# Attention heads in two row tiles of TensorE, with the row maxima taken 1024 columns at a time

## The diff under test

Even heads stay in rows 0 to 32, odd heads go to rows 64 to 96 (`ODD` = 64), so a pair of heads stands in the same columns of two row tiles. The products of the two heads of a pair are issued one behind the other, into two different PSUM banks. The maxima come in 6 groups of two banks (1024 columns) instead of 12 of one: one group in each unit, and one reduction each. In the loop a group waits for the reduction of the group before it; for the first sequence, banks 2 and 3 serve as a second pair. Every stack and every row of maxima is now moved by two DMAs, one for each row tile. The dense products between the first maxima and in the first two units are gone. The mask's and the weighing's access patterns follow the new order of the probabilities.

```diff
-MAXU = 3 * H // 4
+MAXU = 6
...
-        qs = sb("qs", [SROWS, STACKS, H, T], F16)
-        ks = sb("ks", [SROWS, STACKS, H, T], F16)
+        qs = sb("qs", [ODD + SROWS, STACKS, H // 2, T], F16)
+        ks = sb("ks", [ODD + SROWS, STACKS, H // 2, T], F16)
...
-        EX = [PS[:, 2 * n:2 * n + 2, :].rearrange("p a b -> p (a b)") for n in range(2)]
+        EX = [PS[:, 2 * n:2 * n + 2, 0:T + P] for n in range(2)]
...
+        def group_of(v):
+
+            half, r = v // 3, v % 3
+            return (4 * half + 2 * r, 1, T) if r < 2 else (4 * half, 0, P)
+
+        def max_banks(b, v):
+
+            first = 2 if b == 0 and v % 2 == 0 else 4
+            return PS[:, first:first + 2, :]
...
-                eng.dma_start((qs, ks)[n][DH * c:DH * c + DH, b % STACKS, :, :], parts[:, b % 2, n, part, :]).then_inc(
-                    stack_in[b % 2], 16)
+                for side in range(2):
+                    at = ODD * side + DH * c
+                    eng.dma_start((qs, ks)[n][at:at + DH, b % STACKS, :, :], parts[side::2, b % 2, n, part, :]).then_inc(
+                        stack_in[b % 2], 16)
...
-            eng.dma_start(qs[4 * DH:SROWS, b % STACKS, 8 * half:8 * half + 8, :], mneg[:, half, :]).then_inc(
-                m_in[half], 16)
+            for side in range(2):
+                eng.dma_start(qs[ODD * side + 4 * DH:ODD * side + SROWS, b % STACKS, 4 * half:4 * half + 4, :],
+                              mneg[side::2, half, :]).then_inc(m_in[half], 16)
...
             wait(pe, exp_ok, n - 1)
-            for j in range(2):
-                pe.matmul(EX[u % 2][:, T * j:T * j + T], ks[:, b % STACKS, 2 * u + j, 0:P],
-                          qs[:, b % STACKS, 2 * u + j, :], start=True, stop=True)
-            for j in range(2):
-                ins = pe.matmul(EX[u % 2][:, 2 * T + P * j:2 * T + P * j + P], ks[:, b % STACKS, 2 * u + j, P:T],
-                                qs[:, b % STACKS, 2 * u + j, P:T], start=True, stop=True)
+            if b == 0 and u == 1:
+                pe.wait_ge(max_ok, MAXU - 1)
+            for first, keys_of in ((0, slice(0, P)), (P, slice(P, T))):
+                for side in range(2):
+                    of = slice(ODD * side, ODD * side + SROWS)
+                    at = slice(0, T) if first == 0 else slice(T, T + P)
+                    ins = pe.matmul(EX[u % 2][:, side, at], ks[of, b % STACKS, u, keys_of], qs[of, b % STACKS, u, first:T],
+                                    start=True, stop=True)
             ins.then_inc(sc_pe, 1)
...
-            wait(pe, max_ok, n - 1)
-            bank = PS[:, 4 + v % 2, :]
-            g, r = v // 3, v % 3
-            rows = 4 * DH
-            if r < 2:
-                for j in range(2):
-                    h = 4 * g + 2 * r + j
-                    pe.matmul(bank[:, T * j:T * j + T], qs[0:rows, b % STACKS, h, P:T], ks[0:rows, b % STACKS, h, :],
-                              start=(j == 0), stop=False, skip_group_check=True)
-                ins = pe.matmul(bank.rearrange("p (h k) -> p h k", h=2)[:, :, P:T], identb[:], causal[:, 0:2, :],
-                                start=False, stop=True, skip_group_check=True)
-            else:
-                for j in range(4):
-                    h = 4 * g + j
-                    pe.matmul(bank[:, P * j:P * j + P], qs[0:rows, b % STACKS, h, 0:P], ks[0:rows, b % STACKS, h, 0:P],
-                              start=(j == 0), stop=False, skip_group_check=True)
-                ins = pe.matmul(bank, identb[:], causal[:].rearrange("p a b -> p (a b)"),
-                                start=False, stop=True, skip_group_check=True)
+            wait(pe, max_ok, n - 1 if b == 0 else n)
+            slot, of_tile, n = group_of(v)
+            first, heads = P * of_tile, 512 // n
+            for m in range(heads):
+                for side in range(2):
+                    of = slice(ODD * side, ODD * side + 4 * DH)
+                    pe.matmul(max_banks(b, v)[:, side, n * m:n * m + n], qs[of, b % STACKS, slot + m, first:first + P],
+                              ks[of, b % STACKS, slot + m, 0:n], start=(m == 0), stop=False, skip_group_check=True)
+            for side in range(2):
+                ins = pe.matmul(max_banks(b, v)[:, side, :].rearrange("p (m k) -> p m k", m=heads)[:, :, n - P:n],
+                                identb[:], causal[:, 0:heads, :], start=False, stop=True, skip_group_check=True)
             ins.then_inc(max_pe, 1)
...
                     if u >= 2 and has(i + 1):
-                        for v in (2 * (u - 2), 2 * (u - 2) + 1):
-                            maxima(pe, i + 1, 1 - par, v)
-                            if not has(i):
-                                keep_warm(1, 3, P)
+                        maxima(pe, i + 1, 1 - par, u - 2)
                     if falls(i, u, -1, 2):
                         keys(pe, 1)
-                    if i == 0 and u < 2:
-                        keep_warm(2, 6)
...
                     if u >= 2 and has(i + 1):
-                        row_max(dve, i + 1, 1 - par, 2 * (u - 2))
-                        row_max(dve, i + 1, 1 - par, 2 * (u - 2) + 1)
+                        row_max(dve, i + 1, 1 - par, u - 2)
```

More of the change, by code:

```diff
@@ L37 @@
 SROWS = 4 * DH + 1
+ODD = P // 2
 LG, DG = 64 + 4, 128 + 4
@@ L109, in build @@
         identb = sb("identb", [P, P], BF16)
-        ones16 = sb("ones16", [P, STACKS * H * T // P], F16)
+        ones16 = sb("ones16", [P, STACKS * H // 2 * T // P], F16)
         causal = sb("causal", [P, 4, P], BF16)
@@ L374, in _ @@
             sp.wait_ge(ones_ok, 1)
-            sp.dma_start(ks[4 * DH:SROWS, :, :, :], ones16[:]).then_inc(ones_in, 16)
+            for side in range(2):
+                sp.dma_start(ks[ODD * side + 4 * DH:ODD * side + SROWS, :, :, :], ones16[:]).then_inc(ones_in, 16)
             sp.wait_ge(soft_ok, 1)
@@ L415, in negate @@
             act.wait_ge(m_pe, 2 * b + half + 1)
-            wait(act, m_in[half], 16 * b)
+            wait(act, m_in[half], 32 * b)
             act.activation(mneg[:, half, :], MISC[0:H // 2, 0:T], ACT.Copy, scale=-1.0).then_inc(m_neg, 1)
@@ L420, in high_half @@
             act.wait_ge(total, b + 1)
-            wait(act, stack_in[b % 2], 128 * (b // 2))
+            wait(act, stack_in[b % 2], 256 * (b // 2))
             act.activation(parts[:, b % 2, n, 0, :], qk[:], ACT.Copy).then_inc(high, 1)
@@ L514, in _ @@
                         wait(act, av_pe, n - RING + 1)
-                        act.activation(probs[:, u % RING, :], EX[u % 2][:, 0:CHUNK],
+                        act.activation(probs[:, u % RING, :].rearrange("p (j c) -> p j c", j=2), EX[u % 2],
                                        ACT.Exp, scale=SCALE).then_inc(exp_ok, 1)
@@ L633, in mask @@
             pool.wait_ge(exp_ok, n + 1)
-            settle(pool, n)
-            for blocks in (p[:, 0:2 * T].rearrange("p (h q) -> p h q", h=2)[:, :, 0:P],
-                           p[:, 2 * T:CHUNK].rearrange("p (h q) -> p h q", h=2)):
+            heads = p.rearrange("p (j c) -> p j c", j=2)
+            for blocks in (heads[:, :, 0:P], heads[:, :, T:T + P]):
                 pool.affine_select(out=blocks, in_=blocks, compare_op=ALU.is_ge, fill=0.0, base=0,
@@ L773, in scores @@
             if u == 0:
-                pe.wait_ge(m_in[0], 16 * (b + 1))
+                pe.wait_ge(m_in[0], 32 * (b + 1))
             if u == 4:
-                pe.wait_ge(m_in[1], 16 * (b + 1))
+                pe.wait_ge(m_in[1], 32 * (b + 1))
             wait(pe, exp_ok, n - 1)
-            for j in range(2):
-                pe.matmul(EX[u % 2][:, T * j:T * j + T], ks[:, b % STACKS, 2 * u + j, 0:P],
-                          qs[:, b % STACKS, 2 * u + j, :], start=True, stop=True)
-            for j in range(2):
-                ins = pe.matmul(EX[u % 2][:, 2 * T + P * j:2 * T + P * j + P], ks[:, b % STACKS, 2 * u + j, P:T],
-                                qs[:, b % STACKS, 2 * u + j, P:T], start=True, stop=True)
+            if b == 0 and u == 1:
[6 more added lines that the diff above has]
+                                    start=True, stop=True)
             ins.then_inc(sc_pe, 1)
@@ L795, in weigh @@
                 out = weighted(b)[:, h // 8]
-                pe.matmul(out, vst[:, par, 0, h, :], probs[:, u % RING, T * j:T * j + T], start=(h % 8 == 0),
+                pe.matmul(out, vst[:, par, 0, h, :], probs[:, u % RING, (T + P) * j:(T + P) * j + T], start=(h % 8 == 0),
                           stop=False, skip_group_check=True)
-                ins = pe.matmul(out[:, P:T], vst[:, par, 1, h, :], probs[:, u % RING, 2 * T + P * j:2 * T + P * j + P],
+                ins = pe.matmul(out[:, P:T], vst[:, par, 1, h, :], probs[:, u % RING, (T + P) * j + T:(T + P) * (j + 1)],
                                 start=False, stop=(h % 8 == 7), skip_group_check=True)
@@ L806, in maxima @@
             if v == 0:
-                pe.wait_ge(stack_in[b % 2], 128 * (b // 2 + 1))
-            wait(pe, max_ok, n - 1)
```

(41 more changed lines are left out.)

## The computation

```python
# 8 sequences, t = 256 tokens, N_HEADS = 16, HEAD_DIM = 8
q = apply_rope((x @ Wq.T).reshape(b, t, N_HEADS, HEAD_DIM).transpose(0, 2, 1, 3))
k = apply_rope((latent @ Wuk.T).reshape(b, t, N_HEADS, HEAD_DIM).transpose(0, 2, 1, 3))
scores = jnp.einsum('bhqd,bhkd->bhqk', q, k) / np.sqrt(HEAD_DIM)
causal = jnp.tril(jnp.ones((t, t), dtype=bool))
scores = jnp.where(causal, scores, -jnp.inf)
attn = jax.nn.softmax(scores, axis=-1)
out = jnp.einsum('bhqk,bhkd->bhqd', attn, v).transpose(0, 2, 1, 3).reshape(b, t, D_MODEL)
```

## The kernel as it stood

| what | value |
|---|---|
| time, median of 3 executions | 365.81 us (361.87 to 369.4) |
| the profiled execution's own time | 362.54 us |
| its span in the trace | 360.7 us |
| mean granted TensorE clock | 0.936 |
| busy: PE / PE weight loads | 310.6 us (86%) / 223.1 us (62%) |
| busy: DVE / ACT / POOL | 211.6 us (59%) / 122.9 us (34%) / 163.1 us (45%) |
| exponentials of the loop, first and last start | 82.9 us and 284.1 us (64 of them) |

### Profiler output for the unedited kernel

The page is one execution under the profiler, slowest core; times in us unless marked ns, Lnnn a source line. Parts: engine busy times, 40 slices in busy tenths (PEclk is TensorE's granted clock), DMA queues, the critical chain, the costliest instruction groups (busy, mean ns, idle before and its releaser), DMA issues. The chain is left out here.

```text
span 360.7 us, 6541 instructions
## 1 busy us (share of the span) xinstructions
PE 310.6 (86%) x1927; PEld 223.1 (62%) x1944; DVE 211.6 (59%) x597; ACT 122.9 (34%) x290; POOL 163.1 (45%) x342
## 2 busy tenths in 40 slices
PE   1778778899999999999899899999999939688893
PEld 1423365455677667777667667677767813587882
DVE  4867344482555945954964973964756563255551
ACT  1022122404336337337336236234244410233330
POOL 8598142204225227228228317317246462166664
PEclk9989955799999999999999999999999976789998
DMA  8900211420030020020021021021000012323210
GB/s 276 364 1 1 54 52 25 59 34 2 10 48 4 19 41 3 19 41 32 4 49 38 2 49 42 5 50 37 2 0 32 0 59 88 98 69 87 77 52 18
DMA packets 18510, 17.52 MB, mean 49 GB/s; under 512 B 2081, under 2 KB 16417, under 8 KB 18353
## 3 DMA queue, kind: packets, MB, share of 16 engines
q1 hardware_dynamic: 14576, 8.84, 11.9%
q10 hardware_dynamic: 2528, 5.16, 4.2%
q0 software_dynamic: 1376, 3.16, 2.6%
HBM read 8.77 MB, written 4.29 MB: 36 GB/s over the span
## 5 line engine op out<-in xcount | busy, mean ns | idle before, releaser
L637 POOL TENSOR_SCALAR_AFFINE_SELECT arena<-arena 128x256 f32<-128x256 f32 x128 | 50.5, 420 | 119.9 <-ACT arena L515 119.8
L796 PE MATMUL PS<-arena,vst 128*128 128x256 f32 x256 | 80.1, 395 | 1.0 <-POOL arena L637 1.0
L515 ACT ACTIVATE arena<-PS 128x768 f32<-128x768 f32 x64 | 51.8, 810 | 80.3 <-PE PS L782 79.7
L798 PEld LDWEIGHTS PS<-arena,vst 128*128 128x128 f32 x256 | 48.6, 190 | 6.6
L1188 DVE TENSOR_REDUCE mx<-PS 128x2 f32<-128x512 f32 x64 | 42.7, 684 | 16.5 <-PE PS L817 15.9
L798 PE MATMUL PS<-arena,vst 128*128 128x128 f32 x256 | 49.2, 274 | 0.0
L796 PEld LDWEIGHTS PS<-arena,vst 128*128 128x128 f32 x256 | 39.0, 190 | 7.2 <-issue 2.0
L1173 DVE RECIPROCAL iv<-avs 64x128 f32<-64x128 f32 x32 | 30.1, 945 | 16.1 <-ACT avs L534 14.3
L1100 PE MATMUL PS<-second,vst 128*128 x152 | 33.8, 312 | 0.7 <-ACT vst L583 0.7
L930 PE MATMUL PS<-fx,w 128*128 128x512 f32 (+1 forms) x70 | 30.0, 555 | 0.3 <-issue 0.3
L1191 DVE TENSOR_REDUCE mx<-PS 128x4 f32<-128x512 f32 x32 | 22.1, 690 | 13.8 <-remote 13.0
(11 more groups left out here) (204 smaller groups left out, 541.1 us busy)
## 6 DMA issues: line engine op xcount, KB each, us to landing
vst<-sorted_rows SPq DMA_DIRECT2D x19, 128.5 KB, 2.1
qs<-parts SPq DMA_DIRECT2D x32, 64.0 KB
ks<-parts SPq DMA_DIRECT2D x30, 64.0 KB
w<-pack ACTq DMA_DIRECT2D x1, 1040.5 KB, 9.3
X<-x SPq DMA_DIRECT2D x4, 256.0 KB, 8.3
second<-pack ACTq DMA_DIRECT2D x4, 256.0 KB, 10.3
w<-pack ACTq DMA_DIRECT2D x1, 674.0 KB, 7.1
sorted_rows<-blank SPq DMA_DIRECT2D x5, 128.5 KB, 5.2
```

The costliest lines, as they stand in the source:

```text
L515: act.activation(probs[:, u % RING, :], EX[u % 2][:, 0:CHUNK], ACT.Exp, scale=SCALE).then_inc(exp_ok, 1)
L637: pool.affine_select(out=blocks, in_=blocks, compare_op=ALU.is_ge, fill=0.0, base=0, pattern=[[0, 2], [1, P]], channel_multiplier=-1).then ...
L796: pe.matmul(out, vst[:, par, 0, h, :], probs[:, u % RING, T * j:T * j + T], start=(h % 8 == 0), stop=False, skip_group_check=True)
L798: ins = pe.matmul(out[:, P:T], vst[:, par, 1, h, :], probs[:, u % RING, 2 * T + P * j:2 * T + P * j + P], start=False, stop=(h % 8 == 7), ...
```

## On the chip

Faster: a run takes 4.7% less time than it did.

The changed kernel takes 347.57 us (median of 4 executions, 344.17 to 348.04). The kernel before took 361.87, 365.81, 369.40 and 370.43 us beside it (median 367.61). Some executions of the kernel before, here the last two, fell in a slower state of the chip, so every comparison goes by its faster ones, 363.84 us here and 360.70 us in the next batch of runs. The ratio is 0.953, with a 95% interval from 0.940 to 0.967: 16.3 us less.

The account below looks back on a forecast made before the run. TensorE was taken to bound the loop, busy 29.23 of 30 us. 19 us from the loop and net 4 us from the start made 23 us off 365.8: 342 us, range 331 to 358.

Parts of the forecast that it names:

- the loop: The stretch of 64 exponentials: less TensorE time for maxima and scores, counted as 19 us of 28 us.
- the start: Before the loop and in its first units: dense products go, stacks come about 2.6 us later; net 4 us gained.
- That the pairs overlap: In the loop, the two heads of a pair stream together in their two row tiles; given 4 in 5.
- The size of the saving on TensorE: In the loop: maxima 17 us over seven sequences, scores 11 us over 64 units, 28 us together.
- The share that the loop gives back to the time: Two thirds of 28 us, 19 us: VectorE's work shrinks little and a group waits for the reduction before it.
- The strongest way to slower: No overlap, sparser first maxima halve the clock, late stacks; some 8 us lost, 374 us; slower by over 2% given 0.04.

## Review

### Why the prediction was right, and where its terms missed

The prediction said 342 us, faster, from 331 to 358 us; the kernel took 347.57 us. It expected 23 us less (from 365.8 us, which makes 342.8 and not 342); 16.3 us less were measured, so the direction and the range held while the two terms of the sum, the loop and the start, did not come out as put.

The main cause of the gain is the one it named: the two heads of a pair stream through TensorE together in two row tiles. With both heads in one row tile, and groups, banks, waits and DMAs as in the changed kernel, the time was 357.86 us against 343.65 us for the changed kernel on the same chip, where the kernel before took 360.70 us. So 14.2 of the 17.1 us need the second row tile. About 8 us of the 14.2 lie ahead of the loop and in its first sequence, where the clock's half level also lasted longer with one row tile (23.9 us against 17.1). In the rest of the loop, which that does not touch, the second row tile is worth 6.4 of the 9.7 us gained; the other third comes with the rest of the change, by the steps on TensorE with the larger groups; no run has these alone.

**That the pairs overlap (given 4 in 5): right.** In one row tile the scores step 0.43 us to the weighing behind them and 0.34 us to products of 64 rows; in two they step 0.27 and 0.17 us. Four head products of 256 columns step 0.54 us in one tile and 0.33 in two, and two single ones stepped 0.32 before: a pair costs what one product did. Eight of 128 columns step 0.77 and 0.55 us, each with 0.16 us idle before the mask product; without that it is 0.61 and 0.39, against 0.33 for four single ones before, so a short pair costs a little more than one product. The Trainium skill, "TensorE: Matmul & The Clock Gate", Part 3, says that matmuls in different row groups run at the same time. The trace agrees, with 0.33 us in place of 0.54.

**The size of the saving on TensorE (28 us before any discount: 17 of the maxima, 11 of the scores): right, by two causes.** A sequence's groups of products for the maxima took 4 x (2 x 0.53 + 0.65) = 6.8 us by their steps and take 4 x 0.65 + 2 x 0.87 = 4.3 us now, so 2.5 us less, as put, and seven sequences make 17.5 us. The scores save 0.16 to 0.17 us in each of 64 units, 10 to 11 us. Larger groups have a share of their own: in one row tile a sequence's groups take about 4 x 0.86 + 2 x 1.09 = 5.6 us, so 1.2 of the 2.5 us come with the larger groups and 1.3 with the second row tile.

**The share that the loop gives back to the time (two thirds, 19 us): too high.** From the first to the last of the 64 exponentials the loop lost 12.95 us, less than half of 28. What TensorE saved came back as waiting: between 100 and 268 us its listed waits grew from 5.0 to 16.3 us, and the clock dipped to 1.2 GHz once in each of two sequences, at about 1.2 us of time each. The reason given, that VectorE's work shrinks little and groups wait for the reduction before them, points to the right engine, but the wait for that reduction was 0.8 us. The largest was 6.0 us for another job of VectorE, the rotation. VectorE takes its work in order and idles 4.6 us for scales that GpSimd makes only after its indirect DMAs of the unit before; it then works without a gap and delivers a rotation late, and TensorE, now quicker, waits 1.8 us for it. VectorE waited as long for these scales in the kernel before (4.8 us), but there TensorE waited only 0.9 us for the rotation, and its clock stayed up. Sequences 3 and 4 so gained 0.6 us each where the others gained 1.7 to 3.1. With the statistics and scales moved ahead of the indirect DMAs, nothing else changed, these two took 25.0 us in place of 27.4 and 27.3, and the loop 183.72 in place of 188.42 us. Moving TensorE's own jobs behind the weighing did not help (loop 187.69 us): its waits for the rotation fell from 6.1 to 0.7 us and those for reductions rose from 0.8 to 5.6. That VectorE's lateness costs sequences 3 and 4 some 2.3 us each is shown; what sets the others at 25.0 us is not.

**The start (4 us net, from dense products worth over 4 us and stacks 2.6 us later): neither part came as put.** The first exponential came 2.0 us earlier in the first profile and 3.8 us earlier in the second (79.12 us), so the net of 4 was near, but not for the reasons given. Removing the dense products gave nothing that can be measured: put back into the changed kernel they make 344.67 us against 343.65, with ratios of 0.956 and 0.953 whose intervals overlap. Without them TensorE runs at 1.2 GHz for 17.1 us around the loop's start, and what it saves in products it may lose in clock. And the stacks (queries and keys as the DMAs place them for the products) did not come later: eight DMAs of half the size take 5.21 us of the queue where four took 2.58, and the issues of the first sequence's keys ended 1.2 us later (67.56 against 66.33 us), but their data was there sooner, for the first product of the maxima started at 70.09 us against 70.62. The second sequence's stack was issued by 80.4 us for products at 88.96 us. What did bring the first exponential forward is not shown by a run of its own; with one row tile and no dense products it came at 82.06 us, 0.9 us ahead of the kernel before.

**The strongest way to slower (no overlap, half clock, late stacks, 374 us): the clock fell as it said, the other two did not happen.** Even with the overlap taken away and the clock at half for 23.9 us, the kernel took 357.86 us, 2.8 us below the time before.

### What to carry to other kernels

Where products use few rows of TensorE (32 and 33 here), put independent ones in two row tiles and two PSUM banks and issue them one behind the other: here a pair of 256 columns cost what one did. Do not expect the time to fall by all that the bound engine saves: of 28 us of steps, 13 came out of the loop. Then look at the engine that frees the shared buffers, for a gain on the bound engine stops where another's in-order queue waits for something unrelated: here 4.7 us of the loop came back by moving small jobs of VectorE and GpSimd ahead of GpSimd's DMAs. Products that only keep the clock up are worth testing again after every such change: here they bought a full clock and no time.

### What the runs showed of the hardware that was not expected

- The clock fell to 1.2 GHz at about 72 us in the changed kernel, after TensorE had been busy 2.02 of the 4 us from 66 to 70 us, and stayed there for 17.1 us although it was busy 3.0 to 4.0 of every 4 us in between. In sequence 3 it fell for 3.4 us around TensorE's wait of 1.83 us for the rotation. In the kernel before the same wait was 0.87 us, with the scales moved ahead 0.90 us, and the clock stayed at 2.4 GHz.
- The time on the queue went by the number of DMAs and not by their size: 8 of 32 KB took 5.21 us to issue, 4 of 64 KB 2.58 us, 0.65 us each. The share of the DMA engines' time fell meanwhile, from 11.9% to 9.5% for that queue.
- A reduction of 1024 columns over two banks took 1222 ns, two of 512 took 2 x 684 ns: 0.15 us saved for each one left out.
- A product of 128 rows started 0.27 us behind the scores of a pair, one of 64 rows 0.17 us; with one row tile it was 0.43 and 0.34 us.
